# A written-out order of the batches' stages on every engine, and a gather that runs ten experts ahead

## The edit

Every engine's `body(i)`, repeated for i from -2 to 14, is replaced by a straight list `batches()`. The same calls with the same arguments are there, each once, in an order of its own. Where the order gives a PSUM bank another previous reader, TensorE's wait for that bank is replaced to match. The sync engine's writes of rows are put in a matching order, with the rows of batch 5 stored behind the weights of experts 4 to 6. `AHEAD` goes from 4 to 10 and the gather buffers from 8 to 12; the four new ones lie in `late`, the memory that the attention's weights and transposed rows leave free. Slots of weights (8) and result buffers (4) stay.

```diff
-AHEAD = 4
+AHEAD = 10
 NS = 2
 YS = 4
-XS = 8
+XS, XW = 12, 8
...
-        xe = m.take(XS, ROW)
+        xe_first = m.take(XW, ROW)
...
+        l.at = 2 * K * WCOLS + 2 * K * L
+        xe_more = l.take(XS - XW, ROW)
+        def xe(e):
+            room = e % XS
+            return xe_first[:, room] if room < XW else xe_more[:, room - XW]
...
-        def iterations(body):
-            for i in range(-2, B + 7):
-                body(i)
...
 # GpSimd
-            def body(i):
-                if valid(i - 3):
-                    residual(i - 3, 1)
-                    residual_factors(i - 3)
...
-            iterations(body)
+            def batches():
+                row_factors(0)
+                row_factors(1)
+                row_factors(2)
+                row_factors(3)
+                gates(0)
+                gates(1)
+                row_factors(4)
+                output_factors(0)
...
+            batches()
...
-                pool.indirect_dma_start(out=xe[:, e % XS, :], out_offset=None, in_=rows,
+                pool.indirect_dma_start(out=xe(e), out_offset=None, in_=rows,
...
 # TensorE: waits for a bank, one of several
                 if c_ == 0:
-                    if b >= 4:
+                    if b in (4, 6, 7):
                         pe.wait_ge(S["dve_logit"], b - 3)
+                    elif b == 5:
+                        pe.wait_ge(S["dve_keys"], b - 3)
                     else:
                         pe.wait_ge(S["dve_xT"], 2 * b + 1)
...
 # TensorE
-            def body(i):
-                if valid(i - 1):
-                    keys_values(i - 1, 1)
-                    queries(i - 1, 1)
-                if in_loop(i - 6):
-                    h_up(i - 6, 0, 0)
-                    h_up(i - 6, 0, 1)
...
-            iterations(body)
+            def batches():
+                rows_T(0, 0)
+                rows_T(0, 1)
+                keys_values(0, 0)
+                keys_values(0, 1)
+                keys_values(0, 2)
+                keys_values(0, 3)
+                queries(0, 0)
+                blocks_kv(0)
+                gates(0, 0)
+                queries(0, 1)
+                gates(0, 1)
+                rows_T(1, 0)
...
+                queue_table(6)
+                h_up(5, 2, 1)
+                positions(7)
+                h_down(5, 0)
+                queue_table(7)
+                h_down(5, 1)
+            batches()
 # ScalarE and VectorE: body(i) replaced by batches() in the same way
```

More of the change, by code:

```diff
@@ L308, in shared_rows_out @@
                 sp.dma_start(token_rows_of(sums[0], b, D), z_sb).then_inc(S["dma_z"], 16)
[L310 to L313, removed]
+            rows_out(0)
+            rows_out(1)
+            rows_out(2)
+            shared_rows_out(0)
+            rows_out(3)
+            shared_rows_out(1)
             sp.wait_ge(S["pe_kv"], B)
@@ L327, in _ @@
                 load_expert(e)
+            rows_out(5)
             shared_rows_out(3)
@@ L457, in _ @@
-            iterations(body)
+            def batches():
[7 more added lines that the diff above has]
+                output_factors(0)
+                residual(0, 0)
+                residual(0, 1)
+                residual_factors(0)
+                output_factors(1)
+                residual(1, 0)
+                gates(2)
+                row_factors(5)
+                residual(1, 1)
+                residual_factors(1)
+                gates(3)
+                output_factors(2)
+                residual(2, 0)
+                residual(2, 1)
+                output_factors(3)
+                residual_factors(2)
+                gates(4)
+                residual(3, 0)
+                row_factors(6)
+                residual(3, 1)
+                hidden_lo(0, 0)
+                hidden_lo(0, 1)
+                hidden_lo(0, 2)
+                output_factors(4)
+                residual(4, 0)
+                row_factors(7)
+                residual(4, 1)
+                gates(5)
+                residual_factors(3)
+                hidden_lo(1, 0)
+                hidden_lo(1, 1)
+                residual_factors(4)
+                hidden_lo(1, 2)
+                output_factors(5)
+                residual(5, 0)
+                residual(5, 1)
+                residual_factors(5)
+                gates(6)
+                hidden_lo(2, 0)
+                hidden_lo(2, 1)
+                hidden_lo(2, 2)
+                output_factors(6)
+                gates(7)
+                residual(6, 0)
+                residual(6, 1)
+                hidden_lo(3, 0)
+                hidden_lo(3, 1)
+                residual_factors(6)
+                hidden_lo(3, 2)
+                output_factors(7)
+                residual(7, 0)
+                residual(7, 1)
+                residual_factors(7)
+                hidden_lo(4, 0)
+                hidden_lo(4, 1)
+                hidden_lo(4, 2)
+                hidden_lo(5, 0)
+                hidden_lo(5, 1)
+                hidden_lo(5, 2)
@@ L1083, in _, with batches @@
-            iterations(body)
+            def batches():
+                row_stats(0)
+                row_stats(1)
+                rows_lo(0, 0)
+                rows_lo(0, 1)
+                row_stats(2)
+                own_blocks(0)
+                row_stats(3)
+                rows_lo(1, 0)
+                rows_lo(1, 1)
+                head_power(0)
+                head_root(0)
+                output(0)
+                output_lo(0, 0)
+                own_blocks(1)
+                output_lo(0, 1)
+                row_stats(4)
+                rows_lo(2, 0)
+                rows_lo(2, 1)
+                head_power(1)
+                head_root(1)
+                output_stats(0)
+                output(1)
+                output_lo(1, 0)
+                own_blocks(2)
+                output_lo(1, 1)
+                residual_stats(0)
+                rows_lo(3, 0)
+                rows_lo(3, 1)
+                head_power(2)
+                output_stats(1)
+                row_stats(5)
+                head_root(2)
+                gate_rows_lo(0, 0)
+                gate_rows_lo(0, 1)
+                output(2)
+                rows_lo(4, 0)
+                residual_stats(1)
+                output_lo(2, 0)
+                highest(0)
+                own_blocks(3)
+                output_lo(2, 1)
+                softmax(0)
+                rows_lo(4, 1)
+                choose(0)
+                head_power(3)
+                head_root(3)
+                output_stats(2)
+                slot_keys(0)
+                output(3)
+                choices(0)
+                onehot_expert(0)
+                gate_rows_lo(1, 0)
+                codes(0)
+                onehot_slot(0)
+                gate_rows_lo(1, 1)
+                own_blocks(4)
+                output_lo(3, 0)
+                output_lo(3, 1)
+                row_stats(6)
+                chosen_before(0)
+                add_table(0)
+                rows_lo(5, 0)
+                rows_lo(5, 1)
+                highest(1)
+                head_power(4)
+                softmax(1)
+                choose(1)
+                output_stats(3)
+                residual_stats(2)
+                slot_keys(1)
+                h_hidden(0, 0)
+                head_root(4)
+                gate_rows_lo(2, 0)
+                choices(1)
+                output(4)
+                onehot_expert(1)
+                gate_rows_lo(2, 1)
+                output_lo(4, 0)
+                own_blocks(5)
+                codes(1)
+                chosen_before(1)
+                h_hidden(0, 1)
+                onehot_slot(1)
+                h_hidden(0, 2)
+                output_lo(4, 1)
+                rows_lo(6, 0)
+                add_table(1)
+                rows_lo(6, 1)
+                head_power(5)
+                highest(2)
+                output_stats(4)
+                residual_stats(3)
+                softmax(2)
+                choose(2)
+                h_hidden(1, 0)
+                row_stats(7)
+                head_root(5)
+                slot_keys(2)
+                choices(2)
+                output(5)
+                onehot_expert(2)
+                codes(2)
+                onehot_slot(2)
+                chosen_before(2)
+                gate_rows_lo(3, 0)
+                own_blocks(6)
+                h_hidden(1, 1)
+                gate_rows_lo(3, 1)
+                residual_stats(4)
+                output_lo(5, 0)
+                rows_lo(7, 0)
+                add_table(2)
+                h_hidden(1, 2)
+                output_lo(5, 1)
+                highest(3)
+                softmax(3)
+                rows_lo(7, 1)
+                output_stats(5)
+                choose(3)
+                h_hidden(2, 0)
+                head_power(6)
+                slot_keys(3)
+                choices(3)
+                head_root(6)
+                chosen_before(3)
```

(331 more changed lines are left out.)

438 lines of the change are left out of this document (261 added, 177 removed).

## The program it belongs to

```python
x = L0_attn_x                                   # (8, 512, 256)
x = x + _layernorm(attn(_layernorm(x), Wq, Wk, Wv, Wu, Wo))
x = x + _layernorm(ffn(_layernorm(x), gate_w, w1, w2, w3, sw1, sw2, sw3))

# attn, per head of 16 features:
q = relu(x @ Wq) / 4; k = relu(x @ Wk) / 4; v = x @ Wv; u = silu(x @ Wu)
kv = einsum('bhlk,bhlv->bhkv', k, v)
out = (srms_norm(einsum('bhlk,bhkv->bhlv', q, kv)) * u) @ Wo

# ffn, over all 4096 tokens:
scores = softmax(xf @ gate_w.T); gate_vals, idx = top_k(scores, 6)
buf = first 128 tokens that chose each expert   # (64, 128)
xe = xpad[buf]
h = silu(einsum('ecd,eid->eci', xe, w1)) * einsum('ecd,eid->eci', xe, w3)
ye = einsum('eci,edi->ecd', h, w2)
routed = sum over the chosen experts of gate value * ye
z = silu(xf @ sw1.T) * (xf @ sw3.T) @ sw2.T     # shared expert
return routed + z
```

## The kernel as it stood

| | before |
|---|---|
| median of the timed runs | 585.61 us |
| profiled execution, its own time | 584.91 us |
| span in the trace | 583.2 us |
| granted TensorE clock, mean | 0.954 |
| TensorE busy | 497.3 us (85%) |
| VectorE busy | 294.6 us (51%) |
| ScalarE busy | 308.0 us (53%) |
| GpSimd busy | 286.2 us (49%) |
| first gather of an expert's rows issued | 314.8 us |
| last scatter issued | 534.0 us |

### One profiled run, no edit

The page is one execution under the profiler, slowest core; times in us unless marked ns, Lnnn a source line. Parts: engine busy times, 40 slices in busy tenths (PEclk is TensorE's granted clock), DMA queues, the critical chain, the costliest instruction groups (busy, mean ns, idle before and its releaser), DMA issues.

```text
span 583.2 us, 9149 instructions
## 1 busy us (share of the span) xinstructions
PE 497.3 (85%) x2880; PEld 394.9 (68%) x2880; DVE 294.6 (51%) x908; ACT 308.0 (53%) x675; POOL 286.2 (49%) x276
## 2 busy tenths in 40 slices
PE   1999999899999999699875989988899898894670
PEld 1779988778889898577655666665776576572450
DVE  4276479999985759988783111111101111110695
ACT  5555686667755566556551344445344454542153
POOL 4020342314141333423333487878777778864285
PEclk9999999989999999989997899999999899997795
DMA  8930000101010113315122599999999999955983
GB/s 312 393 131 1 1 0 3 46 2 45 2 47 37 46 43 110 115 53 169 64 83 75 139 284 271 252 249 268 226 259 277 218 277 271 271 102 95 363 327 126
DMA packets 46243, 88.26 MB, mean 151 GB/s; under 512 B 5394, under 2 KB 20724, under 8 KB 46196
## 3 DMA queue, kind: packets, MB, share of 16 engines
q1 hardware_dynamic: 33908, 68.79, 35.3%
q0 software_dynamic: 12288, 18.88, 16.1%
HBM read 61.18 MB, written 26.48 MB: 150 GB/s over the span
## 4 chain that ended last, share of the span: by engine, by line
PE 14%; DMA 12%; POOL 10%; issue 9%; DVE 5%; ACT 1%; POOLq 0%; DVEq 0%; SPq 0%
DMA sums<-late,scatter_rows 7%; POOL work L468 5%; DMA work<-token_rows,gather_rows 5%; POOL sums L477 4%; PE bank L1540 4%; PE bank L1560 2%; PE bank L1153 2%; PE bank L1154 2%; PE bank L1155 2%; PE bank L1530 1%; DMA work<-sums 1%; DVE small L1136 1%; DVE small L1134 1%; PE bank L1548 1%; DVE resid L1142 1%
## 5 line engine op out<-in xcount | busy, mean ns | idle before, releaser
L477 POOL DMA_INDIRECT sums<-late,scatter_rows x64 | 101.9, 1593 | 36.1 <-ACT late L762 14.6
L1091 DVE TENSOR_TENSOR late<-late,bank 128x176 f32<-128x176 f32 x64 | 21.6, 338 | 184.9 <-ACT late L749 184.9
L395 POOL TENSOR_TENSOR small<-small,neg_half 128x4 f32<-128x4 f32 (+1 forms) x33 | 34.1, 1034 | 146.5 <-DVE small L824 112.5
L1540 PE MATMUL bank<-work 128*128 128x352 f32 x256 | 89.1, 472 | 0.0
L468 POOL DMA_INDIRECT work<-token_rows,gather_rows x64 | 63.4, 991 | 29.2 <-issue 16.8
L1560 PE MATMUL bank<-work 88*128 88x256 f32 x256 | 66.8, 383 | 0.8 <-ACT late L762 0.7
L1540 PEld LDWEIGHTS bank<-work 128*128 128x128 f32 x256 | 44.9, 195 | 14.3 <-issue 1.2
L1560 PEld LDWEIGHTS bank<-work 88*128 88x128 f32 x256 | 44.0, 192 | 5.0 <-issue 1.4
L1530 PE MATMUL bank<-ident,work 128*128 128x128 f32 x128 | 26.7, 291 | 23.2 <-DMA work<-token_rows,gather_rows 23.0
L1161 PE MATMUL bank<-ident,work 128*128 128x128 f32 x192 | 29.7, 292 | 19.5 <-ACT work L532 10.1
L749 ACT ACTIVATE late<-bank 128x176 f32<-128x176 f32 x64 | 20.3, 318 | 48.7 <-PE bank L1540 48.7
(11 more groups left out here) (199 smaller groups left out, 1285.6 us busy)
## 6 DMA issues: line engine op xcount, KB each, us to landing
work<-w SPq DMA_DIRECT2D x64, 352.0 KB, 4.5
work<-w SPq DMA_DIRECT2D x64, 192.0 KB, 4.8
work<-sums SPq DMA_DIRECT2D x26, 256.0 KB, 6.9
token_rows<-work SPq DMA_DIRECT2D x8, 640.0 KB, 2.9
sums<-z_sb SPq DMA_DIRECT2D x1, 4224.0 KB, 24.4
resid<-x SPq DMA_DIRECT2D x8, 512.0 KB, 9.6
result<-resid SPq DMA_DIRECT2D x16, 256.0 KB, 2.4
sums<-z_sb SPq DMA_DIRECT2D x6, 512.0 KB, 2.6
```

The costliest lines, as they stand in the source:

```text
L395: pool.tensor_tensor(r, ve, neg_half[:, 0:ve.shape[1]], ALU.pow).then_inc(S[root], 1)
L477: pool.indirect_dma_start(out=sums[j], out_offset=bass.IndirectOffsetOnAxis(ap=scatter_rows[:, e:e + 1], axis=0), in_=ye[:, e % YS, :], in ...
L1540: last = nc.tensor.matmul(bank[2 + e % 2][:, 0:2 * F], xeT[:, e % 2, c_, :], w13_sb[slot][:, c_, :], start=(c_ == 0), stop=(c_ == K - 1))
```

## Forecast, written ahead of the run

TensorE was taken to bound the batches; TensorE, DMA engines and GpSimd together ran near their limit in the experts' stage. 585.6 - 4 (batches) - 6 (gathers) gave about 575.5 us, between 565 and 586.

## On the chip

The kernel now needs 3.5% less time.

| | before | after |
|---|---|---|
| median of the timed runs | 586.46 us (583.84 to 588.75, four runs) | 564.05 us (561.11 to 566.21, four runs) |
| ratio, with its 95% interval | | 0.9647 (0.9605 to 0.9688) |
| span in the trace | 583.2 us | 564.4 us |
| granted TensorE clock, mean | 0.954 | 0.966 |
| batches: start to first gather issued | 314.8 us | 299.4 us |

The account below looks back on a forecast made before the run.

Parts of the forecast that it names:

- that of the batches: Eight batches, up to about 300 us: a better order closes TensorE gaps, counted at 4 us, 0 to 10 possible.
- The clock: Batches: gaps also shorten where TensorE's granted clock, 0.97 and 0.93 in two stretches, recovers; no size given.
- The start-up: First 60 us: most of the 15.6 us without matmuls is start-up that no order touches.
- The gather term: Experts' stage: ten gathers ahead instead of four give 6 us, 2 to 9 possible.
- the reason that it is capped: Experts' stage: TensorE's 23.0 us wait does not all return, because GpSimd's rate and the DMA engines' 0.99 remain.
- The idle piece at the head: GpSimd's 6.0 us wait before the first scatter: six more gathers, some 8 us, go into it.
- The feared stall: In-order queues: early waits ahead of ready work cost 1.2 us per batch, 10 us; near 595 us; slower had chance 0.10.

## Looking back

### Why the prediction was right in direction and too small in size

- **The main cause is the written-out order.** With the order alone and the old gather depth the kernel took 570.12 us against 584.19 (ratio 0.9755, 0.9722 to 0.9788), about 14.3 us. With the deeper gather alone in the old order it took 579.67 us (0.9927), about 4.3 us. Their product, 0.9684, lies within the interval of the whole change's 0.9647 (0.9605 to 0.9688). The forecast was faster, at 575.5 us with a range of 565 to 586; the median after was 564.05 us, 22.4 us below the median before, just under the range.
- **The term that was too small is that of the batches, counted at 4 us with 0 to 10 possible.** It measured 14.3 us with the order alone, and 15.4 us in the two traces up to the first gather. The prediction named the right mechanism, closing gaps on TensorE, and saw the gaps of 3.3 and 5.0 us in two stretches of 50 us (from 110 and from 210 us), but it booked less than half of what it saw. The new order closed them nearly whole: TensorE was busy 50.00 and 48.79 us in those stretches, where it had been 46.67 and 45.05.
- **The clock was left out of the sum.** The prediction said that gaps also shorten where the clock recovers and gave that no number. Before the change the granted clock was 0.97 and 0.93 in those two stretches. At 2.4 GHz for 1.00 and 1.2 GHz for 0.50, an estimate of what was lost there is (0.03 + 0.07) x 50 = 5.0 us of work; after the change it was 1.00. In the last 18.4 us before the first gather the clock was 0.81, and in the last 17.4 us after the change 0.90, which by the same sum is 3.5 and 1.7 us. The 6.8 us that this makes in all are near what TensorE's busy time shows: up to the first gather it is busy 275.5 instead of 281.7 us with the same products, 6.2 us less, and idle 23.9 instead of 33.1 us. A gap that sets off a stretch at half clock costs more than its own length, as products of 512 columns at 0.63 instead of 0.39 us behind a 4.48 us gap show. The Trainium skill, in TensorE: Matmul & The Clock Gate, section What's actually happening, says that the default state is throttled and that activity releases the throttle. The trace agrees, with the slow products right behind that gap; the kernel's first products of this size, from 16.57 us on, take 0.63 us as well, and 0.39 us from 20.73 us on, although the clock's row gives 1.00 for that stretch.
- **The start-up was not wholly out of reach.** The prediction said that most of the 15.6 us without matmuls in the first 60 us is touched by no order. That held, at 14.1 us after the change; 1.5 us came back. In other traces the old lists have 16.5 to 16.9 us there and the new ones 14.5 to 15.3.
- **The gaps are not one misplaced call.** Both long gaps, 2.53 and 4.48 us, stood where TensorE's transposes of the attention's output waited for VectorE's product. Moving that product ahead of the choice of slots in the old lists gave 585.01 us against 584.19. VectorE then stood idle itself, 3.03 and 2.40 us, for a product of GpSimd that its own needs, and TensorE waited 3.5 us for the next thing from VectorE, the low part of the gate's rows. Putting the calls back behind one another in the new lists gave 564.91 us, no loss. So the wait runs through several engines' lists: GpSimd could not make its product earlier, because a call ahead of it in GpSimd's list waits for VectorE, 6.33 us at the first gap. For that gap the new lists put GpSimd's product first; it starts at 99.07 instead of 108.25 us, and VectorE's at 101.70 instead of 114.34. VectorE's load is no common cause: in the stretch from 110 to 160 us it was busy for 47.21 us before the change and 40.08 after it, but in the stretch from 210 to 260 us for 41.27 and 42.31. Which of these moves closes the gaps, or whether the products that TensorE now has in front do, was not separated.
- **Half an order is worth less than half.** With the new order for the first part of the calls, the old one for the rest and ten gathers ahead the kernel took 582.33 us (0.9978), although its first 160 us ran as after the change: the lead was lost in a 4.0 us gap at the join, in the old gap behind it, there 4.7 us, and at the lower clock after both (0.83 from 200 to 220 and from 240 to 260 us). With the old order first it took 575.13 us (0.9870). The deeper gather alone gave 0.9927, so the first half of the order kept nothing and the second about 3 us, not clear of noise. How much the joins themselves cost stays open.
- **The gather term, 6 us, was about right, and so was the reason that it is capped.** Alone it gave 4.3 us (2.7 to 5.9 by the interval of its ratio); the experts' stage took 6.8 us less in its trace, and 6.2 us less where it was added to the new order. The idle piece at the head was filled as forecast: GpSimd's wait ahead of the first scatter fell from 6.02 to 0.30 us. TensorE's wait for gathered rows fell from 23.0 to 5.1 us, and most of that was not gained: ScalarE's wait for scatters to land rose from 1.0 to 74.0 us, with TensorE waiting 16.0 us behind it. The stage's middle was bound already, with the DMA engines at 0.99 before and 1.01 after and GpSimd issuing 19 scatters and 18 or 19 gathers in 60 us either way. By these rows the gain sits at the stage's ends: the last gather starts at 484.1 us, 30.2 us ahead of the last scatter (18.0 us before), so that GpSimd's last twelve expert steps hold scatters alone. Whether DMA bandwidth, GpSimd or the scatters' own chain binds the middle was not tried.
- **The feared stall did not come.** An irregular order that puts early waits in front of ready work was priced at 595 us. After the change TensorE's longest wait between 60 and 260 us is 0.9 us.

### What to carry to other kernels

A repeated list with fixed offsets can keep an engine full in one stretch and starve it in another. Look for gaps on the bounding engine, and price each at its length plus, where the trace shows the lower clock behind it, the work lost there. Before believing in one culprit, move that one call, and look at what its own engine then waits for: here the wait went on to GpSimd's list, and only the whole order was worth its 14 us. A deeper prefetch into a stage that is bound elsewhere turns one wait into another; here, by itself, it cut TensorE's wait for rows from 23.0 to 6.0 us and gave 4.3.

### What the runs showed of the hardware that was not expected

VectorE's smallest instructions took seven to nine times as long beside GpSimd. VectorE's timeline of the kernel before, and GpSimd's of the same time:

```profile
239.62 1.59 DVE L967 CAST key_i<-key 128x24 int32<-128x24 f32 x1
241.25 1.19 DVE L968 TENSOR_SCALAR pos_i<-key_i 128x24 int32<-128x24 int32 x1
242.35 0.17 DVE L969 TENSOR_SCALAR e_i<-key_i 128x24 int32<-128x24 int32 x1
```

```profile
239.24 1.94 POOL L416 TENSOR_TENSOR work<-work,small 128x1024 f32<-128x1024 f32 x1
241.14 1.26 POOL L423 TENSOR_TENSOR resid<-resid,work 128x512 f32<-128x512 f32 x1
```

A cast of 24 columns took 1.59 us and ended at 241.21 us, just behind GpSimd's product, which ended at 241.18; the next instruction took 1.19 us and ended at 242.44, behind GpSimd's sum at 242.40. Alone such an instruction took 0.17 us. This lies right ahead of the 4.48 us gap on TensorE. The Trainium skill, in SBUF — State Buffer, section Who interferes with whom, says that VectorE's two-port modes and GpSimd exclude each other for a whole instruction. The trace agrees, with the two ends 0.03 and 0.04 us apart; which mode these instructions ran in no row shows. It happens after the change as well, with up to 1.22 us for a cast of 48 columns, and what it costs the kernel was not tried.
